# Three pairs of PSUM banks, a bias moved from TensorE, and new orders in the halves of an eight-core macaron kernel

## The edit

PT and PU, two more PSUM banks, become a third pair PC, and the units of both halves take the three pairs in turn. In the first half the sigmoid of a tile goes ahead of the two normalisations beside it on ScalarE, the first groups' statistics and transposes are reordered, small loads move to another queue, and the folds write to PX. In the delta rule the inverse's half-step goes between the third and the fourth part of a read-out state's unit. The read-out's bias goes into `m_s` (whose evictions go from ScalarE to VectorE), since the rows multiplied by it carry a known shift, so that VectorE has one operation less for each tile of y; the bias of w2 becomes an add on VectorE. All eight squares of k go to VectorE, four of them before on ScalarE. The mix of the next group is done in one piece, in a third buffer of the transposed input, and the orders of VectorE and ScalarE in the last half follow.

```diff
-        PT = PS("PT", [128, 1024], BF16)
-        PU = PS("PU", [128, 1024], BF16)
+        PTU = PS("PTU", [128, 2048], BF16)
         WX = (PW, PX)
         AB = (PA, PB)
-        PUf = PU.bitcast(F32)
-        TT = (PT, PU)
+        PC = PTU.bitcast(F32)
+        ABC = (PA, PB, PC)
+        PT = PTU[:, 0:1024]
+        PUf = PC[:, 512:1024]
...
+            def r(m, j):
+
+                g = 4 * m + j
+                pe.wait_ge(S.a_xr, 8 * (m + 1))
+                pe.wait_ge(S.wr_in, 16)
+                pe.wait_ge(S.a_x1m, g - 1)
...
+                        i = pe.e.matmul(ABC[2 * g % 3][:, 512 * h:512 * (h + 1)],
...
+            def v(m, j):
+                g = 4 * m + j
+                pe.wait_ge(S.wv_in, 16)
+                pe.wait_ge(S.a_kact, 8 * (m + 1))
+                pe.wait_ge(S.a_sig, g)
...
+                        i = pe.e.matmul(ABC[(2 * g + 1) % 3][:, 512 * h:512 * (h + 1)],
...
                 for j in range(4):
-                    g = 4 * m + j
-                    pe.wait_ge(S.a_xr, 8 * (m + 1))
-                    pe.wait_ge(S.wr_in, 16)
-                    pe.wait_ge(S.a_sig, g)
...
-                            i = pe.e.matmul(PA[:, 512 * h:512 * (h + 1)], xr[:, 512 * ck + 128 * j:512 * ck + 128 * (j + 1)],
...
-                    pe.wait_ge(S.wv_in, 16)
-                    pe.wait_ge(S.a_kact, 8 * (m + 1))
-                    pe.wait_ge(S.a_x1m, g)
...
-                            i = pe.e.matmul(PB[:, 512 * h:512 * (h + 1)], kactT[:, 512 * dk + 128 * j:512 * dk + 128 * (j + 1)],
...
+                    r(m, j)
+                    v(m, j)
+                    for i in range(4):
+                        if j == 1 and FOLD_AT[i] == m:
+                            fold(i, m)
...
+            mix(1, range(6, 8))
+            x1_tile(0, 3, False)
+            for n in (8, 12):
+                for j in range(4):
+                    bn0(n + j)
+                    ag0(n + j)
+                if n == 8:
                     nb(2)
-                    x1_tile(0, 2)
-                    x1_tile(0, 3)
-                else:
-                    if m + 1 < NM:
-                        mix(m + 1, range(8))
-                    nb(m + 2)
-                    for j in range(4):
-                        x1_tile(m, j)
-                for i in range(4):
-                    if FOLD_AT[i] == m:
-                        evict(i)
+            dve_lr(v)
+            for m in range(1, NM):
+                if m + 1 < NM:
+                    mix(m + 1, range(8))
+                nb(m + 2)
+                for j in range(4):
+                    x1_tile(m, j, m + 3 < NM)
+                    for i in range(4):
+                        if j == 2 and FOLD_AT[i] == m:
...
                 a.wait_ge(S.a_vmm, 4 * m)
                 a.e.activation(out=kactT[:, 512 * dk:512 * (dk + 1)], in_=kr, func=AF.Square).then_inc(S.a_kact, 1)
 
...
                     sig(3)
+                    scales(2)
                     for j in range(4):
                         norm0(2, j)
                 else:
...
-                        relu_sq(m, dk)
                     for j in range(4):
+                        sig(j)
                         if m + 2 < NM:
                             norm0(m + 2, j)
                         norm1(m - 1, j)
-                        sig(j)
             return scales, norm1
 
 
...
                 q.e.dma_start(out=x0b[:, C * j:C * (j + 1)], in_=rows(X, j)).then_inc(X1_IN[j], 16)
-            q.e.dma_start(out=ident_b[:, :], in_=IDENT_B[:, :]).then_inc(S.cst_in, 16)
-            for n in EARLY:
-                q.e.dma_start(out=cc[n][:, :], in_=COL[n][:, :]).then_inc(S.cst_in, 16)
+            q.e.dma_start(out=lrb_bc[:, :], in_=ROW["LRB"][:, :].broadcast_to([128, 1])).then_inc(S.rank_in, 16)
+            q.wait_ge(S.wk_in, 16)
             load_x(1)
+            load_xa(0)
+            for j in range(4):
+                tr_ln(1, j)
             if NM > 2:
                 load_x(2)
-            load_xa(0)
-            q.e.dma_start(out=lrb_bc[:, :], in_=ROW["LRB"][:, :].broadcast_to([128, 1])).then_inc(S.rank_in, 16)
-            if NM > 1:
-                for j in range(4):
-                    tr_ln(1, j)
             for m in range(NM):
                 if m == NM - 1:
                     sp_early_c(q)
...
                     for n in range(8):
                         v2_unit(pe, n)
                 for ik in range(NCT):
-                    g_unit(m, ik)
+                    g_unit(m, ik, range(3))
                     if nx:
                         step(m + 1, ik)
+                    g_unit(m, ik, range(3, 4))
...
                 for ik in range(NCT):
-                    g_add(m, ik)
                     if nx:
                         step(m + 1, ik)
-                    else:
+                    g_add(m, ik)
...
-            v.wait_ge(S.rank_in, 16 * 3)
             for h in range(2):
-                v.e.scalar_tensor_tensor(out=yb_bc[:, 512 * h:512 * (h + 1)], in0=WX[h][:, :], scalar=-1.0,
+                v.e.scalar_tensor_tensor(out=rbc[:, 512 * h:512 * (h + 1)], in0=WX[h][:, :], scalar=-1.0 / (C * SHIFT),
                                          in1=outb_f[:, 512 * h:512 * (h + 1)], op0=ALU.mult, op1=ALU.add
                                          ).then_inc(S.m_ybev, 1)
-            v.e.tensor_copy(b2_bc[:, :], b2_f[:, :]).then_inc(S.m_ybev, 1)
-            v.e.tensor_scalar(out=ndg_c[:, :], in0=dng_c[:, :], scalar1=-1.0, scalar2=None, op0=ALU.mult
-                              ).then_inc(S.m_qb, 1)
+            v.wait_ge(S.m_ybev, 2)
+            for cb in range(NCT):
...
             def y(a, j):
                 pe.wait_ge(AT_IN[a % 2], 16 * (NM // 2 + a // 2 + 1))
+                if j < 3:
+                    pe.wait_ge(S.b_x2, 4 * (a - 1) + j + 2)
                 if j == 0:
+                    pe.wait_ge(S.b_t3, 4 * (a - 2) + 3)
+                elif j == 1:
                     pe.wait_ge(S.b_sig, 4 * (a - 1))
-                    pe.wait_ge(S.b_x2, 4 * a - 1)
-                elif j == 1:
+                elif j == 2:
                     pe.wait_ge(S.b_t3, 4 * (a - 1))
-                    pe.wait_ge(S.b_x2, 4 * a)
                 else:
-                    pe.wait_ge(S.b_a1, 4 * a + j - 1)
-                row_mm(AB[j % 2], BT[a % 2], j, m_s).then_inc(S.b_ymm, 1)
+                    pe.wait_ge(S.b_a1, 4 * a + 1)
+                row_mm(ABC[(16 * a + j) % 3], BT[a % 3], j, m_s).then_inc(S.b_ymm, 1)
...
                     pe.wait_ge(S.b_h, 8 * a + dk - 1)
-                col_mm(WX[dk % 2], w1_s, dk, BT[a % 2]).then_inc(S.b_hmm, 1)
+                col_mm(WX[dk % 2], w1_s, dk, BT[a % 3]).then_inc(S.b_hmm, 1)
 
             def r(f, j):
                 g = 4 * f + j
                 pe.wait_ge(S.wr2_in, 16)
                 pe.wait_ge(S.b_xr, 8 * (f + 1))
-                if f + 1 < NM and j == 0:
-                    pe.wait_ge(S.b_a1, 4 * (f + 1) + 3)
-                if f + 1 < NM and j == 1:
-                    pe.wait_ge(S.b_x2, 4 * (f + 1) + 3)
-                pe.wait_ge(S.b_sig, g)
-                row_mm(PA, xrT2, j, wr2_s).then_inc(S.b_rmm, 1)
+                if j == 0:
+                    pe.wait_ge(S.b_a1, min(4 * (f + 1) + 2, NT))
...
+                    pe.wait_ge(S.b_t3, 4 * f + 2)
+                row_mm(ABC[r_bank(f, j)], BT[f % 3], j, wr2_s).then_inc(S.b_rmm, 1)
 
             def v(f, j):
                 g = 4 * f + j
                 pe.wait_ge(S.wv2_in, 16)
-                pe.wait_ge(S.b_kact, 4 * (f + 1))
-                pe.wait_ge(S.b_kact1, 4 * (f + 1))
-                if f + 1 < NM and j == 0:
-                    pe.wait_ge(S.b_a1, 4 * (f + 1) + 4)
...
+                    pe.wait_ge(S.b_x2, min(4 * (f + 1) + 3, NT))
+                    pe.wait_ge(S.b_t3, 4 * f + 1)
+                elif j == 2:
+                    pe.wait_ge(S.b_sig, 4 * f + 2)
+                else:
+                    pe.wait_ge(S.b_sig, 4 * f + 3)
+                row_mm(ABC[v_bank(f, j)], kact2, j, wv2_s).then_inc(S.b_vmm, 1)
 
             def w2(a, j):
                 pe.wait_ge(S.w2_in, 16)
                 pe.wait_ge(S.b_h, 8 * (a + 1))
                 if j == 0:
-                    pe.wait_ge(S.b_a1, 4 * a + 3)
-                    if a >= 1:
-                        pe.wait_ge(S.b_sig, 4 * (a - 1) + 1)
+                    pe.wait_ge(S.b_a1, 4 * (a + 1))
                 elif j == 1:
-                    pe.wait_ge(S.b_a1, 4 * (a + 1))
-                    if a >= 1:
-                        pe.wait_ge(S.b_t3, 4 * (a - 1) + 1)
+                    pe.wait_ge(S.b_sig, 4 * (a - 1) + 1)
+                elif j == 2:
+                    pe.wait_ge(S.b_t3, 4 * (a - 1) + 1)
                 else:
-                    pe.wait_ge(S.b_x2, 4 * a + j - 1)
-                bank = AB[j % 2]
-                for h in range(2):
-                    pe.e.matmul(bank[:, 512 * h:512 * (h + 1)], ones_b[0:1, :], b2_bc[0:1, 512 * h:512 * (h + 1)],
```

(138 more changed lines are left out.)

171 lines of the change are left out of this document (74 added, 97 removed).

## The computation

```python
# x is (8, 8192, 1024) in float32; every weight has 1024 columns, gates_w has 3072
def ffn(x, W_r, W_k, W_v, mu_r, mu_k):
    x_prev = concatenate([zeros, x[:, :-1, :]], axis=1)
    xr = mu_r * x + (1.0 - mu_r) * x_prev
    xk = mu_k * x + (1.0 - mu_k) * x_prev
    return sigmoid(xr @ W_r) * (square(relu(xk @ W_k)) @ W_v)

def delta(x, gates_w, gates_b, lr_w, lr_b, out_w, out_b):
    q, k, v = split(x @ gates_w + gates_b, 3, axis=-1)
    lr = x @ lr_w + lr_b
    k = k / norm(k, axis=-1, keepdims=True)
    A = tril(einsum('ntc,nsc->nts', k, k), k=-1) + eye(T)
    u = solve_triangular(A, v, lower=True)
    score = einsum('nsk,ntk->nst', q, k)
    y = einsum('nst,ntv->nsv', score, lr * u)
    return y @ out_w + out_b

def attn(x):
    x = x + delta(layernorm(x, dn_g, dn_b), ...)
    return x + relu(layernorm(x, mn_g, mn_b) @ w1 + b1) @ w2 + b2

x = x + 0.5 * ffn(_layernorm(x))
x = x + attn(_layernorm(x))
x = x + 0.5 * ffn(_layernorm(x))
```

## The kernel as it stood

| | us |
|---|---|
| time, median of 3 runs (lowest to highest) | 3746.74 (3740.8 to 3752.54) |
| the profiled execution | 3751.14 |
| its span on the slowest core (all cores 3725.4 to 3749.5) | 3749.5 |
| TensorE busy | 3348.1 (89%) |
| VectorE busy | 2099.6 (56%) |
| ScalarE busy | 1343.3 (36%) |
| GpSimd busy | 254.6 (7%) |

### One profiled run, no edit

The page is one execution under the profiler, slowest core; times in us unless marked ns, Lnnn a source line. Parts: engine busy times, 40 slices in busy tenths (PEclk is TensorE's granted clock), DMA queues, the critical chain, the costliest instruction groups (busy, mean ns, idle before and its releaser), DMA issues.

```text
span 3749.5 us, 46770 instructions; the slowest of 8 cores (3725.4 to 3749.5 us)
## 1 busy us (share of the span) xinstructions
PE 3348.1 (89%) x16594; PEld 1504.4 (40%) x16594; DVE 2099.6 (56%) x2915; ACT 1343.3 (36%) x1769; POOL 254.6 (7%) x140
## 2 busy tenths in 40 slices
PE   4697898898999999999998969899999999999997
PEld 1243343344444444444444423333333333333333
DVE  4777777663445445445444255555555565655554
ACT  3355455444333333333332123333333333333332
POOL 2307226000000000000000000000000000000000
PEclk9899999889999999999999979999999999999999
DMA  9567677636111211211216632322332222333321
GB/s 213 153 181 214 180 206 222 152 110 171 34 46 35 57 46 35 57 46 34 57 34 112 129 68 74 75 67 73 79 72 70 75 72 69 77 79 79 79 68 51
DMA packets 480740, 351.55 MB, mean 94 GB/s; under 512 B 405376, under 2 KB 405376, under 8 KB 480512
## 3 DMA queue, kind: packets, MB, share of 16 engines
q1 hardware_dynamic: 462928, 306.57, 32.4%
q0 software_dynamic: 16288, 41.95, 5.3%
q10 hardware_dynamic: 1296, 0.04, 0.0%
HBM read 181.78 MB, written 88.08 MB: 72 GB/s over the span
## 4 chain that ended last, share of the span: by engine, by line
PE 62%; DVE 18%; issue 11%; ACT 6%; DMA 2%; DVEq 0%; SPq 0%; ACTq 0%
PE PA L300 5%; PE PA L1407 5%; PE PB L309 5%; PE PX L1414 5%; PE PW L1414 4%; PE PB L1407 3%; PE PB L1488 3%; PE PA L1488 3%; PE PA L910 3%; PE PW L763 3%; PE PA L851 3%; PE PX L763 3%; PE PB L851 3%; DVE bnA L1546 3%; DVE xrT L381 2%
## 5 line engine op out<-in xcount | busy, mean ns | idle before, releaser
L300 PE MATMUL PA<-wr_s,xrT 128*128 128x512 bf16 x1024 | 257.1, 409 | 59.7 <-ACT r_sb L582 59.7
L309 PE MATMUL PB<-wv_s,kactT 128*128 128x512 bf16 x1024 | 246.3, 396 | 41.6 <-DVE x1b L420 32.2
L1407 PE MATMUL PA<-wr_s,xrT 128*128 128x512 bf16 x1024 | 241.5, 391 | 42.8 <-ACT r_sb L1741 38.3
L1618 DVE SCALAR_TENSOR_TENSOR r_sb<-PB,r_sb 128x1024 f32<-128x1024 f32 x64 | 78.3, 1223 | 350.5 <-PE PB L1407 293.1
L1407 PE MATMUL PB<-wv_s,kact 128*128 128x512 bf16 x1024 | 231.4, 379 | 0.0
L420 DVE SCALAR_TENSOR_TENSOR x1b<-PB,r_sb 128x1024 f32<-128x1024 f32 x64 | 78.3, 1224 | 213.4 <-PE PB L309 147.5
L300 PEld LDWEIGHTS PA<-wr_s,xrT 128*128 128x128 bf16 x1024 | 105.5, 104 | 202.6 <-issue 118.4
L309 PEld LDWEIGHTS PB<-wv_s,kactT 128*128 128x128 bf16 x1024 | 103.5, 101 | 174.4 <-issue 80.6
L1407 PEld LDWEIGHTS PA<-wr_s,xrT 128*128 128x128 bf16 x1024 | 101.6, 100 | 175.0 <-issue 64.1
L1157 ACT ACTIVATE S_b<-S_f 128x1024 bf16<-128x1024 f32 x120 | 126.8, 1057 | 120.4 <-DVE S_f L1049 111.5
L1407 PE MATMUL PA<-m_s,bt 128*128 128x512 bf16 x512 | 118.6, 386 | 47.2 <-DVE a1b L1534 45.6
(11 more groups left out here) (239 smaller groups left out, 6234.7 us busy)
## 6 DMA issues: line engine op xcount, KB each, us to landing
x0a<-X SPq DMA_DIRECT2D x64, 512.0 KB, 5.7
X1S<-x1b SPq DMA_DIRECT2D x64, 512.0 KB, 3.2
x1i<-X1S SPq DMA_DIRECT2D x64, 512.0 KB, 3.8
OUT<-x1i SPq DMA_DIRECT2D x64, 512.0 KB, 2.9
x0b<-X SPq DMA_DIRECT2D x15, 2048.0 KB, 12.7
A0N<-a0nb SPq DMA_DIRECT2D x64, 256.0 KB, 4.7
xtok<-A0N SPq DMA_DIRECT2D x16, 1024.0 KB, 5.8
pstg<-WG POOLq DMA_DIRECT2D x24, 512.0 KB, 5.5
```

The lines of the kernel that those rows point to most:

```text
L300: i = pe.e.matmul(PA[:, 512 * h:512 * (h + 1)], xr[:, 512 * ck + 128 * j:512 * ck + 128 * (j + 1)], wr_s[:, C * ck + 512 * h:C * ck + 512 ...
L309: i = pe.e.matmul(PB[:, 512 * h:512 * (h + 1)], kactT[:, 512 * dk + 128 * j:512 * dk + 128 * (j + 1)], wv_s[:, C * dk + 512 * h:C * dk + 5 ...
L1407: i = pe.e.matmul(bank[:, 512 * h:512 * (h + 1)], lhs[:, 512 * ck + 128 * j:512 * ck + 128 * (j + 1)], rhs[:, C * ck + 512 * h:C * ck + 51 ...
```

## Timing with the edit

Faster: a run takes 6.1% less time than it did.

| | before | after |
|---|---|---|
| undisturbed executions, us | 3740.8 to 3752.79 | 3515.5 and 3519.24 |
| ratio after to before | | 0.9394, 95% interval 0.9373 to 0.9415 |
| profiled execution, us (span of its slowest core) | 3751.14 (3749.5) | 3515.5 (3514.0) |
| TensorE busy | 3348.1 (89%) | 3215.5 (92%) |
| VectorE busy | 2099.6 (56%) | 2155.5 (61%) |

The kernel is 6.1% faster, about 3522 us. The median of the four executions, 3581.99 us, holds two in which the cores of a die had a lower clock than the others; the ratio is that of the undisturbed ones.

The account below looks back on a forecast made before the run. The prediction took TensorE to set the end, busy most of the span and otherwise waiting. Gains of 60, 45, 49 and 15 us sum to 169, which gives 3577; it predicted 3575 us, range 3490 to 3665.

Parts of the forecast that it names:

- The waits of both halves are banks not free yet, so a third pair removes them: Both halves: TensorE waits for unfree PSUM pairs; a third pair takes back 60 of 92 us and 45 of 84.
- One wait of 18.9 us is the last half's first tile, where x1 is still loading: Last half: this wait was set aside from the 84 us; of the other 65 us, 45 were counted as gain.
- The bias of w2 is worth its matmuls, 49 us: Last half: its 128 matmuls leave TensorE whole, 49 us; the 64 adds lie on VectorE, busy 177 of 300 us.
- First half, 60 us: First half: 60 of 92 us of waits taken back; the longest, 22.4 us, belongs to the start, where data arrive.
- A denser first half may run at a lower clock: First half, 700 to 900 us: granted clock of 0.86 might lose the 60 us again; called a smaller threat.
- The half-steps and small waits, 15 us: Half-steps moved in the delta rule, and the smaller waits: 15 us together, called a guess.
- The strongest way to the other side: Last half: loaded VectorE delays t3, stalling y's third tile, then k; 12 us in 16 rounds, 192 us back, ending at 3769.

## Review

### Why the prediction was right in its size, and where its reasons failed

The forecast was 3575 us, from the third pair of banks (60 us in the first half, 45 in the last), the bias of w2 (49) and 15 for the rest. The measured time is about 3522 us (ratio 0.9394), 228 us below before, and its main cause is another than the pairs. **In the last half it is the read-out's bias put into its matrix**, which takes one operation of 1.28 us for each tile from VectorE: with y's sum in two operations again the kernel took 0.9672 of before, 104 us more. Over the four tiles of a group VectorE then took 5.04 us a tile instead of 3.79, while TensorE makes one in 3.45. So VectorE falls further behind, and k's relus, which stand behind its statistics and ScalarE's normalisation, come late: TensorE waited 119 us for them instead of 57. Some 21 of the 104 us may belong to the order of two small steps that went back with the operation; that is an estimate from VectorE's waits, and no run parted the two. **In the first half the new orders and the third pair in part stand in for each other**: the changed kernel with two pairs ended that half 70.4 us earlier than the kernel before on one core, the kernel before with the third pair alone 40.6, both together 81.8.

That the time lies near the forecast is in part luck. The pairs were put at 105 us; undone one half at a time they cost 39, and alone in the kernel before they gave 66. An operation that had no term made up for them.

Step by step:

- *The waits of both halves are banks not free yet, so a third pair removes them.* Wrong as a cause. A wait for a bank names the engine that reads it out, and that engine was late because of its own order or its own load. With two pairs again in the last half the kernel took 27 us more, in the first half 12 (an interval that holds none), against the 45 and 60 forecast. In the last half waits for the sigmoid (55.6 us) and the product (23.9) came back, but half of that was only moved from the waits of k, 57.3 with three pairs and 17.9 with two; the waits of y for its own sums did not come back. With the third pair alone in the kernel before, the waits of y and r there fell from 103 us to 34 and those of k rose from 37.1 to 74.4.
- *One wait of 18.9 us is the last half's first tile, where x1 is still loading.* Misread. It stands in the second group, behind VectorE's mix, which waited 9.6 us for a transposed tile; one of 14.4 us still stands there after the change.
- *One VectorE operation less for each tile of y* was in the change and had no term in the sum. It was looked at as load in a stretch where VectorE was busy 177 of 300 us. That share is an average: with two operations VectorE took 5.04 us a tile over the four tiles of y, against TensorE's 3.45. This is the missing term, 104 us, or some 83 without what may be the order's.
- *The bias of w2 is worth its matmuls, 49 us.* Right: 50 us when it was put back on TensorE alone, and no cost of the adds on VectorE shows.
- *First half, 60 us.* Too small, 81.8 us on one core, and for a mixed reason. With three pairs, but the sigmoid behind the two normalisations and the scales among the relus again, it ended 29.6 us later.
- *A denser first half may run at a lower clock.* It did not: between 600 and 800 us TensorE was busy 199 of 200 us at a granted clock of 1.00, where two cores before had 0.86 and 0.87 between 700 and 900 us (the other six had 0.98 or 0.99 there). What kept the clock of those two low is not shown.
- *The half-steps and small waits, 15 us.* The half-steps of the inverse are worth next to nothing: with them back behind the whole unit the executions took 3513.73 and 3516.45 us against 3515.5 and 3519.24. In their new place they took the waits for their eviction (nb_Q) from 16.2 us to 5.7 and raised those on the sums of the states from 3.2 to 17.2. The stage between the halves is shorter by 22.7 us all the same, and what made it so stays open. The waits of its key matmuls for another eviction of the inverse (nb_MT), 12.6 us in 15 rounds before, are gone whether or not the half-steps stand in the old place, which points to the two banks of those matmuls, whose order was exchanged; no run tried that alone.
- *The strongest way to the other side: the squares and the mix load VectorE, y of the third tile and then k stall, 192 us in all.* Part of this path was there, at a far smaller price. TensorE's waits for that product came to 2.9 us in all, and the mix in one piece changed nothing (1340.8 against 1340.2 us for 15 rounds). But k did stall, 57.3 us in all against 37.1 before, and four squares put back on ScalarE, with the relus' old places, made the kernel 22 us faster than the change as a whole.

Each part of the last half was measured with the others present: 104 for the read-out's bias, 50 for w2's, 27 for the pair, -22 for the squares. They sum to 159 us, more than the 117.6 of its 15 rounds, so these parts do not simply add. A likely reason, which no run shows, is that taking work off VectorE is worth most where TensorE has already been freed by the other parts. The third pair alone, in the kernel before, gave that half only 19.0 us; the read-out's bias alone was not tried there.

### What to carry to other kernels

Before a wait for a PSUM bank is answered with one more bank, set the evicting engine's time over a few tiles, with all that stands between them, beside TensorE's: where it is longer, as 5.04 against 3.45 us a tile, more banks mostly move the wait (the third pair alone gained 19.0 us in that half, and k's waits doubled). There an operation taken out of the tile's chain is worth about its own length, however idle the engine is in the mean: four of 1.28 us a round are 77 us in 15 rounds, and these rounds took 97 us more with them on one core, some 21 of it perhaps the order's. Read an engine's share in the stretch of the tiles and not of the round. And work moved from one engine to another, like the squares, is to be judged by the chain that it joins there.

### What the runs showed of the hardware

TensorE's clock can fall within a round. In the changed kernel TensorE stood idle 2.04 us and, after one block of k, 2.35 us more, and the next block of eight matmuls took 3.45 us where others take 1.89; the granted clock was 0.53 in that stretch, near its lower level of 1.2 GHz, so that such a wait costs more than its length. Blocks of k that took 3.1 to 3.6 us stand in eight of the 15 rounds, with y's sum in two operations in all 15, and in the kernel before in none:

```profile
2939.71 1.67 PE L1439 MATMUL PW<-xkh,wk_s 128*128 128x512 bf16 x7 [2.04 <-ACT r_sb L1745]
2943.73 3.45 PE L1439 MATMUL PX<-xkh,wk_s 128*128 128x512 bf16 x8 [2.35 <-ACT r_sb L1745]
```

```profile
2943.70:2947.20 3.50, 3.47 (x9) 1.31 (x10) 3.20 (x5) 2.68 (x3) 0.00 (x0) 0.53 0.37 69
```

The Trainium skill, "TensorE: Matmul & The Clock Gate", section "HAM oscillation — how this bites in real kernels", says that gaps between groups of matmuls let the clock fall so that the next group starts at half speed. The trace agrees in the outcome, with 0.53 behind idle times of 2.04 and 2.35 us.

VectorE's operations on two SBUF tensors grew longer while GpSimd was busy. The mix's last operation in the first half (eight in each stretch; its columns are the stretch, its length, the busy time of that operation's line, granted clock, DMA share and GB/s) took 12.22 / 8 = 1.53 us each while GpSimd was busy 42.55 of 50 us, and 0.74 while it was busy 4.96:

```profile
400.00:450.00 50.00, 12.22 (x8) 0.92 0.73 216
450.00:500.00 50.00, 5.94 (x8) 0.98 0.73 226
```

GpSimd in the same stretches, in the same columns:

```profile
400.00:450.00 50.00, 42.55 (x22) 0.92 0.73 216
450.00:500.00 50.00, 4.96 (x3) 0.98 0.73 226
```

The Trainium skill, "SBUF — State Buffer", section "SBUF: two separate sides", says that a VectorE operation with two SBUF inputs and a GpSimd operation that reads SBUF take one port pair by an exclusive lock, and that the second to start waits. The trace agrees in that the same operation took 743 ns in the median and 2847 at most, and that this longest one began at 420.90 us, 0.09 us after a sum on GpSimd that lasted 2.39. Of the five waits of r for the product that are left in the first half, those of 8.8, 9.8 and 9.4 us stand in such rounds. One of 8.4 us at 353.5 us does not: GpSimd had been idle since 323.4, and VectorE had waited 9.5 us for a transposed tile. No run took GpSimd's work away.
